# Late two-sided sums beside the low-rank mixture; grouped attention's projections as three fp32r products of split parts

## What was changed

The sums of factors 6 and 7 move from grouped attention into the mixture, which now runs four jobs in each half, seven background steps after each unit. Their results are written to memory from the sums' buffers and loaded into the factor buffers later. Grouped attention's queries, keys and gates are projected from fp32r parts, of which GpSimd makes two for the activations and two for the weights, with double buffers, in the room of the side input and the sums' buffers, and each product becomes three: high x high, high x low, low x high. The first half-step projects as before, and values do throughout. The centring of a group's weights is placed three slots earlier, and the load of gates and values is split in two.

```diff
+LATE = 6, 7
@@ wkv_finish
-    e.tensor_tensor(k.factors[SLOT[l]][:, ct, :], k.nb[j % 2][:, :], k.db[j % 2][:, :], ALU.mult).then_inc(k["factor_ready"].up(), 1)
+    if l in LATE:
+        e.tensor_tensor(k.nb[j % 2][:, :], k.nb[j % 2][:, :], k.db[j % 2][:, :], ALU.mult).then_inc(k["late_factor"].up(), 1)
+    else:
+        e.tensor_tensor(k.factors[SLOT[l]][:, ct, :], k.nb[j % 2][:, :], k.db[j % 2][:, :], ALU.mult).then_inc(k["factor_ready"].up(), 1)
+def lora_late_sync(k, e):
+    for l in LATE:
+        for ct in range(CT):
+            j = 2 * l + ct - 2
+            e.wait_ge(*k["late_factor"].at(j - 2 * LATE[0] + 3))
+            e.dma_start(k.late[l - LATE[0], ct], k.nb[j % 2][:, :]).then_inc(k[f"late_stored{j % 2}"].up(16), 16)
@@ lora_vector (and lora_scalar alike)
-        background = wkv_vector(k, e, [(4 + h, 0), (4 + h, 1)])
+        background = wkv_vector(k, e, [(4 + 2 * h, 0), (4 + 2 * h, 1), (5 + 2 * h, 0), (5 + 2 * h, 1)])
...
-            step(background, 4)
+            step(background, 7)
@@ grouped_vector (the background of grouped_scalar goes alike)
-    background = wkv_vector(k, e, [(6, 0), (6, 1), (7, 0), (7, 1)])
...
-            if s == 6 and n % 2 and n // 2 + 1 < m.KV:
+            if s == 3 and n % 2 and n // 2 + 1 < m.KV:
                 grouped_centre(k, e, n // 2 + 1)
...
-            if new is not None and s < 6:
-                step(background, 2)
@@ grouped_project (grouped_project_gate alike, with the parts m.wgs)
-    mm(e, bank[:, :], [(m.wqk[:, c, hd * D:(hd + 1) * D], k.XC[:, c, half(f % 2)]) for c in range(CT)]).then_inc(k["g_projected"].up(), 1)
+    if f == 0:
+        pairs = [(m.wqk[:, c, cols], k.XC[:, c, half(0)]) for c in range(CT)]
+    else:
+        e.wait_ge(*k["g_split_x"].at(min(f, 2)))
+        e.wait_ge(*k["g_split_qk"].at(f // 2 + 1))
+        pairs = grouped_split_pairs(k, m.wqs[f // 2 % 2], cols, f)
+    mm(e, bank[:, :], pairs).then_inc(k["g_projected"].up(), 1)
+def grouped_split_weights(k, e, raw, parts, done):
+    e.tensor_copy(parts[0][:, :, :], raw[:, :, :]).then_inc(k["g_high"].up(), 1)
+    e.wait_ge(*k["g_high"].at(k["g_high"].total - k["g_high"].base))
+    e.tensor_tensor(parts[1][:, :, :], raw[:, :, :], parts[0][:, :, :], ALU.subtract).then_inc(k[done].up(), 1)
+def grouped_pool(k, e):
+    m = k.grouped
+    grouped_split_x(k, e, 1)
+    for i in range(2):
+        e.wait_ge(*k[f"late_stored{i}"].at(32))
+    for g in range(m.KV):
+        if g:
+            e.wait_ge(*k["load_g_gates"].at(16 * (g + 1)))
+            if g > 1:
+                e.wait_ge(*k["g_gate"].at(8 * g - 8))
+            grouped_split_weights(k, e, m.wg, m.wgs[g % 2], "g_split_gates")
+        e.wait_ge(*k["g_centred"].at(g + 1))
+        if g > 1:
+            e.wait_ge(*k["g_projected"].at(10 * g - 10))
+        grouped_split_weights(k, e, m.wqk, m.wqs[g % 2], "g_split_qk")
+        if not g:
+            e.wait_ge(*k["load_g_gates"].at(16))
+            grouped_split_weights(k, e, m.wg, m.wgs[0], "g_split_gates")
+            grouped_split_x(k, e, 0)
```

More of the change, by code:

```diff
@@ L98, in __init__ @@
         self.db = [b(f"wkv_db{i}", [P, TOK]) for i in range(2)]
+        self.late = nc.dram_tensor("late_factors", [2, CT, P, TOK], F32).ap()
         self.high = self.base
@@ L177, in wkv_vector @@
             e.wait_ge(*k["wkv_num"].at(j))
+        if l == LATE[1]:
+            e.wait_ge(*k[f"late_stored{j % 2}"].at(16))
         e.tensor_scalar(k.euk[:, :], k.kv[:, ct, :], k.vcol("cond_u", l * CT + ct), 30.0, ALU.add, ALU.min).then_inc(k["wkv_exponent"].up(), 1)
@@ L278, in condition_vector @@
 def condition_vector(k, e, l, h):
-    e.wait_ge(*k["factor_ready"].at(2 * l))
+    if l in LATE:
+        e.wait_ge(*k[f"load_factor{l}"].at(16))
+    else:
+        e.wait_ge(*k["factor_ready"].at(2 * l))
     e.wait_ge(*k["sigmoid"].at(2 * l + h + 1))
@@ L1728, in lora_sync, with late_factor_sync @@
         e.dma_start(a[:, :, :], d[name]).then_inc(k["load_r_down"].up(16), 16)
+def lora_late_sync(k, e):
[4 more added lines that the diff above has]
+            e.dma_start(k.late[l - LATE[0], ct], k.nb[j % 2][:, :]).then_inc(k[f"late_stored{j % 2}"].up(16), 16)
+def late_factor_sync(k, e, l):
+    e.dma_start(k.factors[SLOT[l]][:, :, :], k.late[l - LATE[0]].rearrange("c p t -> p c t")).then_inc(k[f"load_factor{l}"].up(16), 16)
 def lora_vector(k, e):
@@ L1832, in lora_scalar @@
     for h in range(NH):
-        background = wkv_scalar(k, e, [(4 + h, 0), (4 + h, 1)])
+        background = wkv_scalar(k, e, [(4 + 2 * h, 0), (4 + 2 * h, 1), (5 + 2 * h, 0), (5 + 2 * h, 1)])
         if h:
@@ L1992, in __init__ @@
         k.at(k.high)
-        self.wgv = b("g_wgv", [P, CT, (R + 1) * D])
+        self.wg, self.wv = b("g_wg", [P, CT, R * D]), b("g_wv", [P, CT, D])
         self.sq, self.turn = [b(f"g_sq{i}", [P, HALF]) for i in range(2)], [b(f"g_turn{i}", [P, HALF]) for i in range(2)]
@@ L2007, in __init__ @@
         self.end = k.base
+        k.at(k.low)
+        self.xs = [b(f"g_xs{i}", [P, CT, TOK], F32R) for i in range(2)]
+        self.wgs = [[b(f"g_wgs{j}{i}", [P, CT, R * D], F32R) for i in range(2)] for j in range(2)]
+        self.wqs = [[b(f"g_wqs{j}{i}", [P, CT, (R + 1) * D], F32R) for i in range(2)] for j in range(2)]
+        assert k.base <= k.high
 def both(a):
@@ L2045, in grouped_sync @@
         quantised_chunk(k, e, i)
+    for i in range(2):
+        e.wait_ge(*k[f"late_stored{i}"].at(32))
+    late_factor_sync(k, e, 6)
+    e.wait_ge(*k["conditioned"].at(10))
     for g in range(m.KV):
+        if g == 1:
+            late_factor_sync(k, e, 7)
         if g:
             grouped_swap_sync(k, e, 2 * g - 2)
+            e.wait_ge(*k["g_split_qk"].at(g))
+            if g == 1:
+                e.wait_ge(*k["g_projected"].at(5))
+            e.dma_start(m.wqk[:, :, :], d["g_qk"][g]).then_inc(k["load_g_qk"].up(16), 16)
+            e.wait_ge(*k["g_split_gates"].at(g))
+            if g == 1:
+                e.wait_ge(*k["g_gate"].at(4))
+        e.dma_start(m.wg[:, :, :], d["g_gv"][g][:, :, 0:m.R * m.D]).then_inc(k["load_g_gates"].up(16), 16)
+        if g:
             grouped_swap_sync(k, e, 2 * g - 1)
-            e.wait_ge(*k["g_projected"].at(10 * g))
-            e.dma_start(m.wqk[:, :, :], d["g_qk"][g]).then_inc(k["load_g_qk"].up(16), 16)
+            e.wait_ge(*k["g_value"].at(2 * g))
+        e.dma_start(m.wv[:, :, :], d["g_gv"][g][:, :, m.R * m.D:]).then_inc(k["load_g_values"].up(16), 16)
         if g > 1:
@@ L2055, in grouped_sync @@
             e.dma_start(m.wo[:, :, :], d["g_wo"][g - 1]).then_inc(k["load_g_wo"].up(16), 16)
-            e.wait_ge(*k["g_gate"].at(8 * g))
-        e.dma_start(m.wgv[:, :, :], d["g_gv"][g]).then_inc(k["load_g_gv"].up(16), 16)
-        if g:
             quantised_chunk(k, e, g + 1)
@@ L2247, in grouped_vector, with grouped_last_vector @@
                 quantised_greatest(k, e, (0, 1, 3, 5, 6).index(n))
-            if new is not None and s < 6:
-                step(background, 2)
-    grouped_last_vector(k, e, background)
-def grouped_last_vector(k, e, background):
+    grouped_last_vector(k, e)
+def grouped_last_vector(k, e):
     a = k.grouped.STEPS - 1
@@ L2288, in grouped_last_vector @@
     quantised_weights(k, e, 2)
-    run_out(background)
     arrive(k, e)
@@ L2364, in grouped_scalar @@
     m = k.grouped
-    background = wkv_scalar(k, e, [(6, 0), (6, 1), (7, 0), (7, 1)], True)
     for n in range(m.PASSES - 2):
@@ L2390, in grouped_scalar @@
                 grouped_log(k, e, new)
-                if n % 2:
-                    step(background, 1)
                 grouped_root(k, e, new, 0, 2)
@@ L2410, in grouped_scalar @@
                 grouped_copy(k, e, new, s)
-            if new is not None and s < 6:
-                if n or s:
-                    step(background, 4 if n == 0 and s == 1 else 1 if s == 5 and n % 2 else 2)
     grouped_last_scalar(k, e)
-    run_out(background)
 def grouped_last_scalar(k, e):
@@ L2449, in grouped_free, with grouped_split_pairs @@
     return k.banks[x % 2]
+def grouped_split_pairs(k, weights, cols, f):
+    return split_pairs([[w[:, c, cols] for w in weights] for c in range(CT)], [[x[:, c, half(f % 2)] for x in k.grouped.xs] for c in range(CT)])
 def grouped_project(k, e, f, j):
@@ L2454, in grouped_project @@
     hd = j - 1 if j else m.R
-    conditioned(k, e, 4, f % 2)
-    e.wait_ge(*k["g_centred"].at(f // 2 + 1))
+    cols = slice(hd * D, (hd + 1) * D)
+    if f == 0:
+        conditioned(k, e, 4, 0)
+        e.wait_ge(*k["g_centred"].at(1))
+        pairs = [(m.wqk[:, c, cols], k.XC[:, c, half(0)]) for c in range(CT)]
+    else:
+        e.wait_ge(*k["g_split_x"].at(min(f, 2)))
+        e.wait_ge(*k["g_split_qk"].at(f // 2 + 1))
+        pairs = grouped_split_pairs(k, m.wqs[f // 2 % 2], cols, f)
     bank = grouped_free(k, e, f, j)
-    mm(e, bank[:, :], [(m.wqk[:, c, hd * D:(hd + 1) * D], k.XC[:, c, half(f % 2)]) for c in range(CT)]).then_inc(k["g_projected"].up(), 1)
```

(42 more changed lines are left out.)

## The computation

```python
# _bi_wkv(r=x, k=side, v=side, w, u, time_emb), for each of the eight blocks
decay = exp(-exp(w)) * (0.5 + 0.5 * tf)
a = a * decay + ekv_t ; b = b * decay + ek_t     # scans over time, forward and reverse
num = nf + nb - ekv + euk * v ; den = df + db - ek + euk
out = sigmoid(r) * (num / maximum(den, 1e-8)) * (0.8 + 0.2 * tf)

# the two blocks that matter here
x = x + _L1_ffn_ref(_L1_cond2_ref(x, ...), ...)  # base products plus low-rank parts, 2 of 8 experts a token
x = x + _L2_attn_ref(_L2_cond_ref(x, ...), ...)  # grouped attention:
qkv = x @ w_qkv.T                                # 16 query heads, 16 gates, 4 keys, 4 values, of 128
q = layernorm(q) ; k = layernorm(k) ; rope(q) ; rope(k)
out = softmax(causal(q k^T / sqrt(128))) @ v * sigmoid(gate) ; return out @ w_o.T
```

## The kernel as it stood

| | before |
|---|---|
| time, median of 3 runs | 1629.18 us (1627.47 to 1632.87) |
| the profiled execution, its span | 1629.31 us, 1628.1 us |
| TensorE busy in the span | 1464.5 us (90%) |
| VectorE | 1202.9 us (74%) |
| ScalarE | 890.5 us (55%) |
| GpSimd | 371.1 us (23%) |
| mixture's units, first half; second half | about 452 to 545 us; 570 to 660 us |
| grouped attention | 676 to 1045 us |

### One profiled run, no edit

One profiled execution on the slowest core, in us unless ns is written; L12 is line 12 of the kernel. 1 busy time (PEld: TensorE's weight loads), 2 busy tenths in 40 slices (PEclk: granted clock), 3 DMA queues, 4 the chain that ended last, 5 costly groups with the idle time before them and its releaser, 6 DMA issues.

```text
span 1628.1 us, 16550 instructions
## 1 busy us (share of the span) xinstructions
PE 1464.5 (90%) x5269; PEld 789.8 (49%) x5280; DVE 1202.9 (74%) x1962; ACT 890.5 (55%) x1604; POOL 371.1 (23%) x239
## 2 busy tenths in 40 slices
PE   5886999999899999988999999767888888999998
PEld 2444465577444444444555555333233333477776
DVE  8784686466476367588898988686999999656655
ACT  6454286456233123468787878476866534245443
POOL 1000432160100001000000000020489876023332
PEclk9996999999899999999999999887999999999999
DMA  4001793350400000221121212102000000111110
GB/s 136 1 1 42 266 328 129 81 108 1 155 0 0 0 16 1 73 61 56 27 74 24 77 21 83 48 1 85 0 1 0 1 1 0 55 44 45 55 44 27
DMA packets 45942, 88.18 MB, mean 54 GB/s; under 512 B 10208, under 2 KB 27552, under 8 KB 43552
## 3 DMA queue, kind: packets, MB, share of 16 engines
q1 hardware_dynamic: 40768, 61.42, 13.1%
q0 software_dynamic: 5088, 25.69, 4.5%
HBM read 70.44 MB, written 7.22 MB: 48 GB/s over the span
## 4 chain that ended last, share of the span: by engine, by line
PE 34%; DVE 9%; ACT 6%; issue 4%; POOL 4%; PEldq 1%; DMA 0%; POOLq 0%; DVEq 0%; SPq 0%; ACTq 0%; PEld 0%
PE bank L159 25%; PE bank L3282 3%; POOL s_bu L3177 3%; DVE s_bu L2997 2%; PE bank L2522 2%; PE bank L2498 1%; DVE s_bu L2992 1%; PE bank L3208 1%; DVE g_p L2169 1%; PE bank L2509 1%; DVE g_th L2188 1%; PEldq L147 1%; POOL q_t L2745 1%; DVE q_g L2727 0%; ACT g_p L2335 0%
## 5 line engine op out<-in xcount | busy, mean ns | idle before, releaser
L3177 POOL TENSOR_TENSOR s_bu<-s_rep,s_du 128x1024 f32<-128x1024 f32 x64 | 150.5, 2356 | 88.7 <-ACT s_rep L3045 52.7
L2992 DVE TENSOR_TENSOR_SCAN s_bu<-bank,s_bu 128x1024 f32<-128x1024 f32 x64 | 146.0, 2282 | 4.7 <-POOL s_bu L3177 2.7
L159 PE MATMUL bank<-e_xs,e_wsp 128*128 128x512 f32 x528 | 127.7, 391 | 0.7 <-issue 0.7
L3282 PE MATMUL bank<-s_bu,ident 128*128 128x512 f32 x256 | 123.1, 603 | 0.7 <-DVE s_dl L2949 0.2
L3061 ACT ACTIVATE bank<-s_dl,s_an 128x510 f32<-128x510 f32 x128 | 82.8, 683 | 53.1 <-DVE s_bu L2992 53.1
L2745 POOL TENSOR_TENSOR q_t<-q_t,q_g 128x704 f32<-128x704 f32 x8 | 13.7, 1718 | 429.0 <-ACT q_t L2790 429.0
L159 PEld LDWEIGHTS bank<-e_xs,e_wsp 128*128 128x128 f32 x528 | 99.0, 188 | 22.8 <-issue 1.9
L159 PE MATMUL bank<-r_am,r_b 128*128 128x512 f32 x240 | 106.0, 592 | 1.4 <-DVE r_am L1789 1.4
L1855 ACT ACTIVATE r_sl<-bank 128x512 f32<-128x512 f32 x28 | 16.7, 598 | 128.7 <-PE bank L159 128.6
L159 PE MATMUL bank<-conditioned,g_wqk 128*128 128x512 f32 x160 | 79.6, 623 | 8.0 <-ACT g_th L2360 7.8
L3392 DVE TENSOR_TENSOR e_s<-e_s,bank 128x512 f32<-128x512 f32 (+1 forms) x50 | 34.3, 686 | 68.8 <-ACT e_s L3524 68.7
(11 more groups left out here) (529 smaller groups left out, 3521.4 us busy)
## 6 DMA issues: line engine op xcount, KB each, us to landing
g_turn<-g_q SPq DMA_DIRECT2D x64, 128.0 KB, 2.3
e_wgu<-in_e_gu SPq DMA_DIRECT2D x22, 256.0 KB, 2.7
b_vw<-b_values SPq DMA_DIRECT2D x48, 64.0 KB, 3.3
e_wd<-in_e_down SPq DMA_DIRECT2D x22, 128.0 KB, 2.7
r_w<-in_r_w SPq DMA_DIRECT2D x3, 896.0 KB, 8.2
g_wqk<-in_g_qk SPq DMA_DIRECT2D x4, 640.0 KB, 4.0
g_wgv<-in_g_gv SPq DMA_DIRECT2D x4, 640.0 KB, 3.8
g_wo<-in_g_wo SPq DMA_DIRECT2D x4, 512.0 KB, 3.5
```

What stands on the lines that cost most here:

```text
L159: last = e.matmul(out, lhs, rhs, start=start and n == 0, stop=stop and n == len(pairs) - 1, skip_group_check=True)
L2992: e.tensor_tensor_scan(b, flat(k.pairs[n % 2][:, :, :]), b, 0.0, ALU.mult, ALU.add).then_inc(k["s_scanned"].up(), 1)
L3177: e.tensor_tensor(m.bu[n % m.NBU][:, :, :], m.rep[:, 2 * np:2 * np + 2, :], m.du[:, et, half(h)].unsqueeze(1).to_broadcast([P, 2, HALF]), ...
L3282: summed = e.matmul(banks[6][:, :], k.ident[:, :], m.bu[(n - 1) % m.NBU][:, i, :], start=np == 0 and i == 0, stop=np == m.NP - 1 and i == ...
```

## Timing with the edit

New time over old: 1.0275, so slower.

The kernel takes 1675.76 us (median of 4, 1670.8 to 1681.65) where it took 1629.18: the ratio is 1.0275, with a 95% interval of 1.0231 to 1.0319. It is slower, by 46.6 us. The profiled execution took 1681.65 us (span 1680.2), the longest of the four.

The account below looks back on a forecast made before the run. Both changed stages were taken as bound by TensorE. Gains of 22 and 6 us less 3 us made a net 25; with 12 us lost in the mixture, 1629 - 25 + 12 = 1616 us, range 1600 to 1636.

Parts of the forecast that it names:

- an average: Mixture, per pair of units: 16 fp32 products take TensorE 13.8 us; VectorE takes 13.2 us, plus overlap with GpSimd.
- TensorE will wait 2 to 3 us about five times: Mixture: stretches with long sums exceed VectorE's room and one unit's product frees the next's bank; 12 us lost over both halves.
- opposite case: VectorE becomes the mixture's bound and ScalarE's logarithms delay gates: 18 us lost per half, 1640 us; chance of slower 0.16.
- saving by fp32r products: Grouped attention, seven of eight half-steps: 126 products, each 0.18 us shorter as three fp32r products, save 22 us on the path.
- this overlap: Grouped attention: GpSimd's splits are ready ahead of use but slow VectorE where they overlap; 3 us lost.
- relief of grouped attention: Sum jobs leaving grouped attention give back 6 us from 676 to 756 us; in steady steps they are off the path.
- The way through memory: The factors' way through memory was forecast to hide, with no term in the sum.
- -25 + 12: Whole kernel: net gain of 25 us, less 12 us lost in the mixture, from 1629 to 1616 us.

## Afterwards

### Why the prediction was wrong

A time of 1616 us was forecast, 13 us less than before; 1675.76 us were measured, some 46 more.

**The main cause is the placing of four more sum jobs in the low-rank mixture.** With the added jobs left out and all else of the change kept, the kernel took 1621.18 us and the mixture ended at 676.0 us of the span instead of 730.8; with the move of the jobs alone, fp32 projections kept, the kernel took 1666.42 us and the mixture ended at 724.3. The forecast gave this 12 us, from an average: 13.8 us of TensorE for a pair of units against 13.2 us of VectorE. The average itself was not far off. VectorE is busy 95.3 of 110 us in the first half's units and 94.1 of 105 in the second's; that is not full, but it is 2 and 5 us more than the 93 and 89 us that these stretches took before, so load alone accounts for 7 of the 33 us lost in them. The step that failed is the one from the average to "TensorE will wait 2 to 3 us about five times", 12 us. In the profiled execution the waits of this kind, for a unit's product, were six and came to 18.2 us, against 1.1 before. They are 17 of the 54 us by which the mixture grew there. Of the other 37, 16.3 are slower matmuls, 13.1 and 6.2 are waits at the ends of the halves, and the forecast had no term for any of the three. Four things were missed:

- An engine that works in order takes up a unit's gate only when its seven background steps are through. One gate was ready at 460.65 us and was taken up at 463.86; TensorE idled 3.69 us for it. Before the change VectorE started the products of neighbouring units, through most of a half, by turns about 4 us and 8.5 to 10 us apart; a unit's own two operations with seven scans take 5.4 us. Two such shares fit a pair, but one doesn't fit its short gap.
- ScalarE's part of the jobs crowds the same loop. With seven steps a unit, one job's logarithm and inverse and the next job's exponential stand between two gates, 7 us with three table loads of 1.28 us. VectorE's work halved for six of the eight jobs took about 19 us from the mixture, ScalarE's functions turned into copies took 5, and both together took 34 of its 47. So neither engine's work is the whole cause, and the two together are most of it; with both lightened, the units of the second half took 81.2 us, as long as before the change (81.5). The Trainium skill, in "ScalarE: Activation LUTs", section "What ACT_TABLE_LOAD costs", gives 1283 ns for such a load, and the trace agrees with its 1.28 us. The further 1380 ns of drain that the same section counts to a switch do not show here: a load begins 0.02 us after the function before it has ended (654.07 and 654.09 us), and a function 0.01 us after its load (653.00 and 653.01).
- A wait can be paid twice. After the idle 3.69 us, eight records took 6.50 us instead of 3.44, at a granted clock of 0.53, which is the 1.2 GHz level for most of the stretch. Four of the six waits for a unit's product were followed by such a stretch, and two of 2.14 us were not. In the whole mixture TensorE idles 38 us more and takes 16 us more for the same 536 records in the profiled execution, and 29 and 19 us more in the kernel with the move alone.
- The end of each half had no term. Two jobs of 24 steps filled 48 of 56 places behind a half's units and were done before its last unit; four jobs fill 96 of 98. VectorE's last steps, and ScalarE's last logarithm and inverse, now stand before the low-rank sums on which TensorE's last products wait: 13.1 us of waiting in the profiled execution, 7.1 us in the kernel with the move alone, and 6.2 us in both for the last units' weighted products. In the kernel with the move alone 33 of the 47 us were lost between the first and the last unit's product of the halves, and 14 behind the last.

The forecast's opposite case, VectorE binding the mixture with ScalarE's logarithms delaying gates, 18 us in each half, comes nearest to what happened, since gates were held up on both engines. But VectorE was not the bound by its load alone, and the case, given 0.16, was too small as well: 36 us in both halves, where about 47 were lost.

**The saving by fp32r products was sized nearly right, and lost again.** 22 us were forecast at 0.18 us a product, 3.2 us for a half-step of 18 products. Where no weights are split, half-steps fell from the 41.7 us of the kernel with the move alone to 39.0, which is 2.7 us. But the two later half-steps in which GpSimd splits a group's queries and keys take 46.6 us: VectorE operations of 0.69 us that read two SBUF operands took 1.74 and 3.26 us beside splits of 1.65 and 3.21 us. With those splits made short for two of the groups, their half-steps fell from 46.6 to 41.25 us, the stage from 366.5 to 355.4 and the kernel's time to 1665.14 us. The forecast had 3 us for this overlap; it cost over 10 us in those two half-steps alone. The Trainium skill, in "SBUF — State Buffer", section "Who interferes with whom", says that a VectorE instruction with two SBUF inputs contends with a GpSimd instruction that reads SBUF, and that the one which issued first holds the shared pair for the whole instruction; the trace agrees, since the operation of 3.26 us ends 0.55 us after the split it ran into. Another 2.3 us in each of these half-steps remain when the splits are short. The centring, two operations of 1.5 us, stands there in its new place, but that it is the cause was not tried.

As much again is lost at the stage's start. From the causal mask's load, which opens it, to the third half-step's products it took 107.8 us, against 98.8 in the kernel with the move alone, though some fp32r products fall there already. Twelve of GpSimd's split operations, 23.8 us in all, stand in the first 80 us, and one VectorE operation took 3.25 us beside a split of 3.20; no run took these away, so how much of the 9 us is theirs stays open.

**The relief of grouped attention was undersized.** 6 us were forecast for taking the jobs out, in its first steps alone. The kernel with the move alone has 358.8 us there against 371.2, so 12.4 us: 5.4 up to the third half-step's products, and the rest 1.4 us in each of the five distances between later ones, which had been taken for bound by TensorE alone. The forecast's 6 us for the first steps were right, and what it missed is the steady ones. On top of that the fp32r parts, their splits and the new place of the centring add 7.7 us (366.5 against 358.8): as built, they cost this stage more than they bring it.

**The way through memory did not hide altogether.** In the kernel with the move alone the first rotation of a key begins 16.1 us after the load of the causal mask, with which grouped attention opens, against 9.5 before, and VectorE waits 11.0 us for the swapped halves. The factor's 1 MB is loaded just ahead of them. That it is this load which delays them was not tried.

The sum in place of the forecast's -25 + 12: in the mixture +47, in grouped attention -12.4 by the jobs' leaving and +7.7 by the fp32r parts, +42 in all, of the 46.6 between the medians. The other 4 us were not traced to a place.

### What to carry to other kernels

Background work that is stepped between the instructions of a loop with a feedback (product, gate, product) should be held against the shortest gap of that loop on each engine that steps it, not against its average: here the short gap was about 4 us, and seven steps with the unit's own two operations take 5.4 us or more. Whether fewer steps in the short gaps and more in the long ones would have saved the loss was not tried. Where an engine is busy all the time, a wait can be followed by a stretch at the lower clock: here four waits of 2.49 to 4.04 us for a unit's product cost 1.5 to 3.1 us more in the eight records behind each, while two of 2.14 us cost nothing more. Check too whether the background is still running behind the last item of the loop. And before work is given to GpSimd, list the two-operand VectorE operations that will stand beside it: in the pairs seen here the hold-up was about as long as what was left of the GpSimd instruction, so such work is better placed in short pieces or where VectorE has none of them; only making it short was tried, and it took 11.1 us off the stage (366.5 to 355.4).

### What the runs showed of the hardware that had not been expected

- After a wait of 3.69 us on TensorE came a stretch at half rate: 6.50 us for eight records instead of 3.44. After two waits of 2.14 us the next eight records took 3.54 us, and after two of 3.11 us, for the last units' weighted products, the next four took 1.82 and 1.83.
- A GpSimd cast of 1280 elements in a row took 1.31 to 1.65 us and the subtraction after it 2.95 to 3.21 us, and either held up one VectorE operation for about its own remaining length. It isn't only operations with two SBUF tensors: a tensor_scalar of 64x256 on VectorE, with one, took 2.32 us beside a GpSimd subtraction of 2.49 us, where it takes 0.35 alone.
- The same mixture, instruction for instruction, ended at 723.7, 724.3 and 730.8 us in three profiles, where the one with four jobs ended at 676.0 and 676.8. Why the third was longer was not found.
